# Twelve decoder sublayers on one core: the heads of an expert attention summed on another engine, experts picked and values quantised by other operations

### Which function is being tuned?

```python
def _L2_ffn_ref(x, Wq, Wk, Ws, Wd, Wv, Wo):
    H, DH, E, SEL = (8, 64, 5, 2)
    def _topk_mask(logits, k):
        _, idx = jax.lax.top_k(logits, k)
        return jnp.sum(jax.nn.one_hot(idx, logits.shape[-1], dtype=logits.dtype), axis=-2)
    ...
    gl_v = (x @ Ws).reshape(b, t, h, e)
    wv = _topk_mask(gl_v, SEL) * jax.nn.sigmoid(gl_v)
    xv = jnp.einsum('btd,edk->btek', x, Wv)
    v = jnp.einsum('bthe,btek->bhtk', wv, xv)
    probs = jax.nn.softmax(jnp.einsum('bhid,bhjd->bhij', q * scale, k), axis=-1)
    attn = jnp.einsum('bhij,bhjd->bihd', probs, v)
    gl_o = (x @ Wd).reshape(b, t, h, e)
    return jnp.einsum('bthe,bthk,ekd->btd', _topk_mask(gl_o, SEL), attn, Wo)

def _L3_ffn_ref(x, weight, bias):
    # grid: +-(m/8) and +-(1 + m/8) * 2**(e-1), m = 0..7, e = 1..3; largest 7.5
    def _mx_quantize(t, eps=1e-30):
        blocks = t.reshape(rows, K // 32, 32)
        scales = jnp.maximum(jnp.max(jnp.abs(blocks), axis=-1) / 7.5, eps)
        return _nearest_on_grid(blocks / scales[..., None], _GRID), scales
    ...
    return (xq * xs) @ (wq * ws).T + bias
```

### What was edited?

The sums over the eight heads move from TensorE to VectorE: one reduction over experts 0 to 3 and one over expert 4 for each batch element, and TensorE turns the sums in three transposes. GpSimd's products are laid out by expert for that, and the steps after the sums come two half-steps later. The two experts of both gates are picked together: a maximum, the first place that equals it, that place masked, and the same again. Quantising takes the step of the grid from the exponent's bits. All lists in `TURNS` are new.

```diff
-            y, y2, a, b, inv, rnd = (at(n * j, n) for j in range(6))
-            top, scale, rs = (at(6 * n + blocks * j, blocks) for j in range(3))
+            y, step, inv, rnd = (at(n * j, n) for j in range(4))
+            top, scale, down, rs = (at(4 * n + blocks * j, blocks) for j in range(4))
...
+            link(nc.vector.tensor_scalar(down, scale, -0.125, None, ALU.mult), wait=False)
             link(nc.vector.reciprocal(rs, scale))
             link(nc.vector.tensor_tensor(blk(y), blk(src), bc(rs, 2, 32), ALU.mult))
-            link(nc.vector.tensor_tensor(y2, y, y, ALU.mult))
-            link(nc.vector.tensor_scalar(a, y2, 4.0, -4.0, ALU.is_ge, ALU.mult))
-            link(nc.vector.tensor_scalar(b, y2, 16.0, -2.0, ALU.is_ge, ALU.mult))
-            link(nc.vector.scalar_tensor_tensor(inv, a, 8.0, b, ALU.add, ALU.add))
-            link(nc.vector.tensor_tensor(y, y, inv, ALU.mult))
+            link(nc.vector.tensor_scalar(step.bitcast(U32), y.bitcast(U32), 0x7F800000, None, ALU.bitwise_and))
+            link(nc.vector.tensor_scalar(step, step, 1.0, None, ALU.max))
+            link(nc.vector.tensor_scalar(inv.bitcast(U32), step.bitcast(U32), 0x7F800000, None, ALU.bitwise_xor))
+            link(nc.vector.scalar_tensor_tensor(y, inv, 4.0, y, ALU.mult, ALU.mult))
             link(nc.vector.tensor_scalar(rnd, y, ROUND, ROUND, ALU.add, ALU.subtract))
             link(nc.vector.tensor_tensor(y, y, rnd, ALU.subtract))
             link(nc.vector.scalar_tensor_tensor(y, y, -0.5, rnd, ALU.is_equal, ALU.subtract))
-            link(nc.vector.scalar_tensor_tensor(a, a, 0.25, b, ALU.mult, ALU.add))
-            link(nc.vector.tensor_scalar(a, a, 0.125, -0.125, ALU.mult, ALU.add))
-            link(nc.vector.tensor_tensor(y, y, a, ALU.mult))
-            link(nc.vector.tensor_tensor(blk(dst), blk(y), bc(scale, 2, 32), ALU.mult))
+            link(nc.vector.tensor_tensor(y, y, step, ALU.mult))
+            link(nc.vector.tensor_tensor(blk(dst), blk(y), bc(down, 2, 32), ALU.mult))
...
-            L2F_HALVES = 2 * GROUP + 7
+            L2F_HALVES = 2 * GROUP + 9
...
-                    g = (h - 7) // 2
+                    g = (h - 9) // 2
                     if h % 2 and 0 <= g < GROUP:
-                        pe.wait_ge(*at("l2f_o_parts", g + 1))
+                        pe.wait_ge(*at("l2f_summed", g + 1))
...
-                        for b in range(2):
-                            for n in range(WH):
-                                m = nc.tensor.matmul(bank(g % 2)[:, 128 * b:128 * b + 128],
-                                                     o_parts[g % 2][:, b, n], ident,
-                                                     start=n == 0, stop=n == WH - 1)
-                        pe.wait_ge(*at("l2f_expert4", GROUP + g + 1))
-                        for n in range(WH):
-                            m = nc.tensor.matmul(bank(g % 2)[0:64, 256:384], o_part4[g % 2][:, n], ident,
-                                                 start=n == 0, stop=n == WH - 1)
+                        for b, n in ((0, 128), (1, 128), (2, 64)):
+                            m = nc.tensor.transpose(bank(g % 2)[0:n, 128 * b:128 * b + 128],
+                                                    per_expert[g % 2][:, 128 * b:128 * b + n], ident)
                         m.then_inc(sem("l2f_out_turned"), 1)
                         yield
-                    for g in {10: (0, 1), 12: (2,), 14: (3,)}.get(h, ()):
+                    g = (h - 10) // 2
+                    if h % 2 == 0 and 0 <= g < GROUP:
...
-                act.wait_ge(*at("l2f_picked", 1))
+                act.wait_ge(*at("l2f_picked", 2))
...
-                    rank_experts(0)
+                    pick_experts()
+                    nc.vector.tensor_tensor(o_pick_flat, best1[:, GE:2 * GE], gl_rest[:, GE:2 * GE], ALU.add
+                                            ).then_inc(sem("l2f_picked"), 1)
+                    yield
                 if i == 1:
...
-                    nc.vector.scalar_tensor_tensor(v_pick_flat, glrank[0], 2.0, flat_sig, ALU.is_lt, ALU.mult
-                                                   ).then_inc(sem("l2f_picked"), 1)
-                    yield
-                    rank_experts(1)
-                    nc.vector.tensor_scalar(o_pick_flat, glrank[1], 2.0, None, ALU.is_lt
+                    dve_link(nc.vector.tensor_tensor(best1[:, 0:GE], best1[:, 0:GE], gl_rest[:, 0:GE], ALU.add))
+                    nc.vector.tensor_tensor(v_pick_flat, best1[:, 0:GE], flat_sig, ALU.mult
                                             ).then_inc(sem("l2f_picked"), 1)
...
+                    g = (h - 7) // 2
+                    if h % 2 and 0 <= g < GROUP:
+                        dve.wait_ge(*at("l2f_o_parts", g + 1))
+                        dve.wait_ge(*at("l2f_expert4", GROUP + g + 1))
+                        if g >= 2:
+                            dve.wait_ge(*at("l2f_out_turned", g - 1))
+                        a = per_expert[g % 2].rearrange("p (e d) -> p e d", e=NE)
+                        dve_link(nc.vector.tensor_reduce(a[:, 0:4], o_parts[g % 2].rearrange("p e h d -> p e d h"),
+                                                         AX.X, ALU.add), wait=False)
+                        nc.vector.tensor_reduce(a[:, 4], o_part4[g % 2].rearrange("p h d -> p d h"), AX.X,
+                                                ALU.add).then_inc(sem("l2f_summed"), 1)
+                        yield
...
+            def best_expert(x, dst):
+
+                order = bc(c("first5"), 1, 2 * WH * GROUP)
+                dve_link(nc.vector.tensor_reduce(gl_top, of_experts(x), AX.X, ALU.max))
+                dve_link(nc.vector.tensor_tensor(of_experts(ahead), of_experts(x), bc(gl_top, 2, NE), ALU.is_equal))
+                dve_link(nc.vector.tensor_tensor(of_experts(ahead), of_experts(ahead), order, ALU.mult))
+                dve_link(nc.vector.tensor_reduce(gl_first, of_experts(ahead), AX.X, ALU.max))
+                dve_link(nc.vector.tensor_tensor(of_experts(dst), of_experts(ahead), bc(gl_first, 2, NE), ALU.is_equal))
+
+            def pick_experts():
+
+                best_expert(gl_both, best1)
+                dve_link(nc.vector.scalar_tensor_tensor(gl_rest, best1, -3e38, gl_both, ALU.mult, ALU.add))
+                best_expert(gl_rest, gl_rest)
...
                     if g >= 2:
-                        pool.wait_ge(*at("l2f_out_turned", g - 1))
+                        pool.wait_ge(*at("l2f_summed", g - 1))
                     for e in range(4):
-                        part = o_parts[g % 2][:, e // 2, :, WD * (e % 2):WD * (e % 2) + WD]
-                        m = nc.gpsimd.tensor_tensor(part, o_kept[g % 2], bc(o_pick[:, g, :, e], 2, WD), ALU.mult)
+                        m = nc.gpsimd.tensor_tensor(o_parts[g % 2][:, e], o_kept[g % 2], bc(o_pick[:, g, :, e], 2, WD),
+                                                    ALU.mult)
```

More of the change, by code:

```diff
@@ L10 @@
 U8 = mybir.dt.uint8
+U32 = mybir.dt.uint32
 ALU = mybir.AluOpType
@@ L69 @@
 CON, CON_N = columns([("ident", 128), ("low", 128), ("up", 128), ("sup", 128), ("row0", 128), ("hm16", 16), ("hq4", 4),
-                      ("hm4", 4), ("incl", 128), ("causal", 128), ("scan", 512), ("tie8", 64), ("tie5", 25), ("pick", 128),
+                      ("hm4", 4), ("incl", 128), ("causal", 128), ("scan", 512), ("tie8", 64), ("first5", 5), ("pick", 128),
                       ("cos", 128), ("sin", 128), ("ones", 128)])
@@ L94, in constants @@
     put("tie8", np.tile((np.arange(8)[None, :] < np.arange(8)[:, None]).reshape(1, 64), (128, 1)))
-    put("tie5", np.tile((np.arange(5)[None, :] < np.arange(5)[:, None]).reshape(1, 25), (128, 1)))
+    put("first5", np.tile(5.0 - np.arange(5), (128, 1)))
     put("pick", np.tile((np.arange(32)[None, :] // DH == np.arange(4)[:, None]).reshape(1, 128), (128, 1)))
@@ L154 @@
         (
[L155 to L159, removed]
@@ L160 @@
-            "1111111101000101110011101111100101000010000110101000000001011110001100001001101000110101001101101010"
-            "1111010101110111111010000100101000000011110100111111111001001111100001111111111111000000100101010111"
-            "1"),
-        (
-            "001100101011000001001001001001000011001011111101001010110001101100110110010110110111101")),
+            "0100000111000100001000000100001001010001000100111011010101110011001100000000101001110100111011010111"
+            "1111111101110001110111001000000010010100010000100011001010011001011101101111111101101100000000000110"
@@ new lines @@
+            "0100001010001010000100000001010101010110010101111010111001111101110010110011110011110111011101010101"
+            "0001001100011101001111110010100000100011001101001010010101001000001111010101100011100110101110011010"
+            "1000000110011010001001010110001111010111001101101111101011110110100000000101010010001010010001101011"
```

(99 more changed lines are left out.)

### Where does the old version spend its time?

How to read it: one execution, slowest core, us unless ns; L and a number is a source line. 1 busy time by engine, 2 the same in 40 slices (tenths; PEclk the granted TensorE clock), 3 DMA queues, 4 the chain that set the end, 5 groups by cost and what they waited for, 6 DMA issues and landing times.

```text
span 928.2 us, 17202 instructions
## 1 busy us (share of the span) xinstructions
PE 787.5 (85%) x6971; PEld 569.7 (61%) x6971; DVE 558.7 (60%) x1241; ACT 425.3 (46%) x869; POOL 188.1 (20%) x180
## 2 busy tenths in 40 slices
PE   5999999998987687997999988887786999768941
PEld 3976666775855555665555565665664978656741
DVE  4456643124379686337576885759669772166576
ACT  3444567446645454452433453556346535134520
POOL 6011000002012010000102143524515843203000
PEclk9999999999996765697999997898667998889975
DMA  8400000000000000000000000000000000000000
GB/s 321 201 1 2 1 2 1 1 1 1 1 1 0 1 2 1 1 1 1 1 1 1 1 2 1 1 2 1 2 1 1 1 2 1 1 1 1 2 1 23
DMA packets 2510, 13.68 MB, mean 15 GB/s; under 512 B 296, under 2 KB 704, under 8 KB 1920
## 3 DMA queue, kind: packets, MB, share of 16 engines
q1 hardware_dynamic: 2432, 12.59, 3.5%
HBM read 12.06 MB, written 0.52 MB: 14 GB/s over the span
## 4 chain that ended last, share of the span: by engine, by line
PE 70%; DVE 18%; ACT 6%; issue 3%; POOL 1%; DMA 1%; SPq 0%; DVEq 0%; ACTq 0%; POOLq 0%
PE PS L509 8%; PE PS L1001 6%; PE PS L987 6%; PE PS L479 5%; PE PS L538 4%; PE PS L1984 3%; PE PS L544 3%; DVE mx L496 2%; PE PS L1685 2%; PE PS L1498 2%; PE PS L1989 2%; PE PS L1692 2%; PE PS L1506 2%; PE PS L1738 2%; DVE X L430 2%
## 5 line engine op out<-in xcount | busy, mean ns | idle before, releaser
L519 ACT ACTIVATE PT<-PS 77x512 f32<-77x512 f32 (+1 forms) x128 | 75.2, 592 | 109.2 <-PE PS L509 109.1
L509 PE MATMUL PS<-con,E 128*77 128x128 f32 (+1 forms) x608 | 106.1, 304 | 11.2 <-ACT PT L519 4.8
L509 PEld LDWEIGHTS PS<-con,E 128*77 128x77 f32 (+1 forms) x608 | 75.3, 159 | 52.5 <-issue 36.3
L462 POOL TENSOR_TENSOR SP<-KT,con 128x308 f32<-128x308 f32 (+1 forms) x40 | 30.4, 791 | 353.3 <-ACT KT L636 168.9
L496 DVE TENSOR_REDUCE mx<-PS 128x8 f32<-128x616 f32 (+1 forms) x80 | 70.4, 880 | 49.8 <-PE PS L479 24.0
L479 PE MATMUL PS<-SP,QT 32*128 32x308 f32 (+1 forms) x320 | 70.5, 533 | 17.5 <-DVE E L497 9.1
L966 DVE SCALAR_TENSOR_TENSOR Y<-PS,SP,Y 128x128 f32<-128x128 f32 x128 | 36.0, 344 | 58.2 <-PE PS L1001 41.4
L987 PE MATMUL PS<-XT,w 128*128 128x512 f32 x128 | 62.7, 610 | 3.9 <-ACT PT L1023 2.4
L538 PE MATMUL PS<-PT,VS 77*32 77x128 f32 (+1 forms) x1024 | 56.3, 294 | 2.0 <-ACT PT L519 2.0
L497 DVE TENSOR_TENSOR E<-PS,mx 128x616 f32<-128x616 f32 (+1 forms) x60 | 54.8, 913 | 2.1
L544 PE MATMUL PS<-PT,con 77*32 77x128 f32 (+1 forms) x1024 | 54.9, 289 | 0.0
(11 more groups left out here) (390 smaller groups left out, 1764.2 us busy)
## 6 DMA issues: line engine op xcount, KB each, us to landing
w<-w_in SPq DMA_DIRECT2D x2, 2048.0 KB, 15.2
w<-w_in SPq DMA_DIRECT2D x1, 2325.5 KB, 22.1
w<-w_in SPq DMA_DIRECT2D x1, 2003.5 KB, 26.6
con<-con_in SPq DMA_DIRECT2D x1, 760.5 KB, 6.8
row<-row_in SPq DMA_DIRECT2D x1, 713.0 KB, 7.2
X<-x_in SPq DMA_DIRECT2D x2, 256.0 KB, 2.8
out<-X SPq DMA_DIRECT2D x2, 256.0 KB, 2.0
ctx_all<-ctx_in SPq DMA_DIRECT2D x1, 308.0 KB, 7.7
```

Of the source, the lines that this page charges most:

```text
L509: t = nc.tensor.transpose(bank(2)[0:K, j * 128:(j + 1) * 128], src[:, h * K:(h + 1) * K], ident)
L519: nc.scalar.activation(PT[0:K, m % 2, 512 * half:512 * half + 512], bank(2)[0:K], ACT.Exp, scale=scale).then_inc(sem("probs_kept"), 1)
```

### What were the times without the change?

| what | us |
|---|---|
| runs (3): median, lowest, highest | 931.86, 928.28, 932.46 |
| the profiled execution: its own time, its span | 930.02, 928.2 |
| busy in the span: TensorE, VectorE, ScalarE, GpSimd | 787.5, 558.7, 425.3, 188.1 |

### What was expected?

TensorE was taken to bound the last expert attention before the change and VectorE after it. The gains, 21 - 3 + 4 + 3.5, came to about 26 us, giving 906 us, between 889 and 922.

### Did it help?

The kernel now needs 5.1% less time.

The changed kernel takes 882.00 us (median of 4 runs, 878.11 to 885.25), the kernel before 930.07 us beside it. The ratio is 0.9488 (95% interval 0.9455 to 0.9520): 48 us less. A run over 1.5% above the fastest of its kernel counts as slow, and the ratios in this document leave such runs out, while the medians hold all runs. The profiled execution of the kernel after took 878.11 us, the fastest of its four, and its span is 876.3 us; so the two traces lie 51.9 us apart and the medians 48.

The account below looks back on a forecast made before the run.

Parts of the forecast that it names:

- the engine named as the new bound: Last expert attention: VectorE, its load rising to 68 us against about 42 for TensorE.
- The sums leave TensorE's chain: Last expert attention: 47.9 us of head additions become 6.6 us of transposes, so TensorE loses 41 us.
- The stretch can give back 21 us at most: Last expert attention, 714 to 803 us: VectorE at 68 us caps the gain; 3 us taken off for new waits.
- I count 4 us, since only the second stream's picks delay its own work: Picking of experts: one shorter pass saves an estimated 7 us of VectorE for each stream, 4 us counted.
- The order ... is rewritten for the whole kernel; I count it as zero: Turns of the two streams, whole kernel: no gain or loss counted, only a wider range.
- Quantising: Both quantisings at the end, in VectorE's chain: estimated 1.8 us less each, 3.5 us in all.
- The way to the other side: Lower TensorE clock, sums slower beside GpSimd, turns adding waits in first 640 us: together 945 us; chance of slower 0.05.

### Why was the prediction right in its direction and too small?

The forecast was 906 us (889 to 922); 882 us were measured, below the range. The kernel became faster as forecast, and the engine named as the new bound was the right one, but the gain was 48 us and not 26. The step that failed most is the order in which the streams take turns, counted as zero without a reason: it was worth 14 to 21 us. The second is the shorter picking of experts, counted at 4 us and measured at 14.

The main cause of the measured outcome is that adding up eight heads left TensorE, which had set the end in the expert attention, and went to VectorE, which had room. With the sums alone put back on TensorE the changed kernel took 906.3 us, 24 us more (30 by the ratios to the kernel before). With the old ranking of experts alone put back it took 896.0 us, 14 us more. With the old order of steps put back up to the expert attention it took 895.7 us, also 14 more; the new order put into the kernel before by itself took that from 930 to 909 us. With the old quantising put back it took 884.3 us, 2 us more. These parts, taken out one at a time, add up to 54 us and not to 48; why was not shown.

- **The sums leave TensorE's chain.** The forecast was 41 us of TensorE less, and a gain of 21 - 3 = 18 us because VectorE becomes the bound. TensorE's 47.9 us became 5.9, and VectorE is busy 75.4 of the 81 us of the second stream's expert attention. The bound was named rightly, and the gain was 24 us.
- **"The stretch can give back 21 us at most".** That the forecast of 18 us came near the 24 is partly luck, as two errors worked against each other. The sums cost VectorE 37.7 us and not 24; by the prediction's own sum (89 us less VectorE's 44 and the sums) that leaves 7 us to give back. And the sum held the old stretch, 714 to 803 us, fixed with all eight elements' sums and VectorE's other work in it. In the kernel after, the first stream's four sums start at 660, 672, 678 and 693 us, two of them before the second stream enters at 676.8. That early start does not come from the move: with the sums back on TensorE, and the new order and the shorter picking kept, they begin at 672 us as well, against 719 in the kernel before.
- **"I count 4 us, since only the second stream's picks delay its own work".** The 7 us of VectorE for each stream were right (26.5 us of ranking against 12.7 for both streams), the counting was wrong: 14 us of time. Both streams share VectorE in one order. With the old ranking back, 8.9 us were lost between the first stream's entry into this layer and the second's, because the first stream's ranking stood ahead of the second stream's steps in the layer before.
- **"The order ... is rewritten for the whole kernel; I count it as zero".** This was the largest wrong step: 14 to 21 us by the medians (17 and 16 by the ratios), won before the changed attention begins. In the traces the old order leaves TensorE at a granted 0.50 from 340 to 380 us, the new one at 0.62.
- **Quantising**, forecast 3.5 us: 4.2 us less in the trace over both streams; the times (2.3 us, intervals overlapping) neither confirm nor refute it.
- **The way to the other side**: a lower clock for a lighter TensorE did come, 0.71 against 0.88 over the second stream's expert attention, and the kernel was faster all the same; what the clock cost was not separated. The sums did not run slower beside GpSimd (3.74 us beside it, 3.60 alone), and the new turns took time out of the first 640 us.

What stays open: how much of the 14 to 21 us of the early order is clock and how much waiting, what the new order from the expert attention on is worth to the new operations, and what the sums' move is worth without the new order; no run separates these.

### What carries over to other kernels?

When an engine that sets the end does bulk work which another engine with room can do, move it even if the other engine is no faster at it: here 42 us of TensorE were bought with 38 us of VectorE, and the time fell by 24. Before setting a cap by "the old stretch less the new bound's load in it", ask which of the work can start earlier. Price a rewritten order of two interleaved streams by a run of its own, and charge the work of an engine that takes its steps in one fixed order to both streams, not only to the one it is done for.

### What did the runs show of the hardware?

VectorE's sums over heads, whose inner index steps over 64 elements, took 3.60 to 3.81 us for 2048 elements (1.8 ns each), while the softmax's reduction of 1024 elements that lie in a row took 1.21 us (1.2 ns each). Short groups alone do not explain it: the picking's reduction of 320 elements, in groups of five and not of eight, took 0.48 us (1.5 ns each). The Trainium skill (SBUF — State Buffer, Specifications (TRN2)) says that the on-chip memory SBUF has lines of 16 bytes and that each step to a new line pays a penalty. The strided sums agree in direction, but a sum over heads that lie side by side was not tried.

One 800-element operation of the ranking took 0.99 us or 1.73 us within one kernel. In the changed kernel with the ranking back, VectorE in order of time:

```profile
617.31 0.99 DVE L378 TENSOR_TENSOR PT<-PT,con 128x800 f32<-128x800 f32 x1
...
624.88 1.73 DVE L378 TENSOR_TENSOR PT<-PT,con 128x800 f32<-128x800 f32 x1
```

and GpSimd in the same kernel, which did not work from 611.5 us until its four multiplications here:

```profile
622.26 7.03 POOL L2211 TENSOR_TENSOR VS<-XR,w 128x512 f32<-128x512 f32 x4 [10.77 <-DVE w L2134]
```

The strided reductions of the kernel after did not stretch. The sum at 734.25 us took 3.74 us beside four multiplications of GpSimd:

```profile
734.18 4.11 POOL L2240 TENSOR_TENSOR w<-KT,w 128x512 f32<-128x512 f32 x4
```

The sum at 750.31 us took 3.60 us, after GpSimd had finished (750.13). The Trainium skill (SBUF — State Buffer, SBUF: two separate sides) tells of a port pair that GpSimd and a VectorE operation with two inputs in SBUF take for a whole instruction, one shutting out the other. The trace agrees with it: the operation with two inputs stretched and the reduction with one did not.
